# The last group's exponentials, weighted values and turning in two halves by queries over two score banks, and scores issued further up

### What is the reference?

```python
xn = layernorm(x)                                   # x: 32 x 256 x 128
q = einsum('bse,oe->bso', xn, wq) + bq
qh = q.reshape(16, b, s, 8)                         # raw reshape: 16 tokens make 256 positions of 8
attn = softmax(einsum('hbqd,hbkd->hbqk', qh, qh) / sqrt(128))
out = einsum('hbqk,hbkd->hbqd', attn, qh).reshape(b, s, 128)
attention = einsum('bse,oe->bso', out, wu) + bu
h = silu(tlin(xn, w1)) * tlin(xn, w2)               # tlin: ternary weights times a scale per output
h = gelu(tlin(h, h1)); h = gelu(tlin(h, h2))        # 512 wide
y = x + attention + tlin(h, w3)
```

### What does the change do?

The last group's exponentials are divided by queries instead of by pairs of banks: each instruction takes one half of the 256 queries over all four banks of scores. Its weighted values are computed for each half (`last_weighted_values`), the first into bank 4 and the second into bank 5, and the block's turning is done in two instructions (`turn_last`), each for one half of the queries. The last block's output lies in banks 4 and 5 instead of bank 7. Beside this TensorE's order of scores, weighted values, flips and projections is rewritten for groups 5 to 14, and VectorE's order for blocks 1 to 5.

```diff
+    def output_bank(s):
+        return bank[:, 4] if s == SUBS - 1 else sub_bank(s)
...
+            def turn_last():
+                to = o_tok[:, (SUBS - 1) % 2].rearrange("p (part x) -> p part x", part=2)
+                dve.wait_ge(sem["pv_done"], GROUPS)
+                nc.vector.transpose(to[:, 0], bank[:, 4, 0:POS]).then_inc(sem["half_turned"], 1)
+                dve.wait_ge(sem["pv_done"], GROUPS + 1)
+                both = bank[:, 4:6, POS:2 * POS].rearrange("p h (j x t) -> p j h x t", x=HALVES, t=BLOCK_TOK)[:, :, :, 0]
+                dve.wait_ge(sem["half_turned"], 1)
+                nc.vector.transpose(to[:, 1], both).then_inc(sem["o_turned"], 1)
...
-            for s in range(1, SUBS - 2):
-                turn_outputs(s)
-                if s == 3:
-                    read_worst()
-                features_out(s)
-                if s == 1:
-                    turn(6)
-                if s == 3:
-                    turn(7)
-                    raise_flag()
-                add_attention(s)
+            turn_outputs(1)
+            features_out(1)
+            add_attention(1)
+            turn(6)
+            turn_outputs(2)
+            features_out(2)
+            turn_outputs(3)
+            add_attention(2)
+            read_worst()
+            features_out(3)
+            turn(7)
+            add_attention(3)
+            raise_flag()
+            turn_outputs(4)
+            features_out(4)
+            add_attention(4)
+            turn_outputs(5)
+            features_out(5)
+            add_attention(5)
+            flag = general["flagged"](dve)
             turn_outputs(SUBS - 2)
-            flag = general["flagged"](dve)
...
+            def last_exponents(part):
+                act.wait_ge(sem["scores_done"], 2 * GROUPS)
+                act.wait_ge(sem["pv_done"], GROUPS - E_RING)
+                asked = slice(part * P, (part + 1) * P)
+                to = probs[:, (GROUPS - 1) % E_RING].rearrange("p h g (c n) -> p (h g) c n", c=CHUNKS)[:, :, :, asked]
+                nc.scalar.activation(to, bank[:, 0:QUADS].rearrange("p g (c n) -> p g c n", c=CHUNKS)[:, :, :, asked],
                                      ACT.Exp, bias=mem["shift"][:, 0:1], scale=SCORE_SCALE).then_inc(sem["exp_done"], 1)
...
+            def last_weighted_values(part):
+                s, h, n = SUBS - 1, HALVES - 1, GROUPS - 1
+                pe.wait_ge(sem["exp_done"], 2 * n + part + 1)
+                for c in range(CHUNKS):
+                    for g in range(QUADS):
+                        rows = slice(g * QUAD, (g + 1) * QUAD)
+                        to = (bank[rows, 4, 0:POS], bank[rows, 5, POS:2 * POS])[part].rearrange("p (j x t) -> p j x t", x=HALVES, t=BLOCK_TOK)
+                        last = nc.tensor.matmul(to[:, :, 1 - part], v_all[:, s, HALVES * g + h, c * HD:c * HD + QUAD],
+                                                probs[:, n % E_RING, g // 2, g % 2, c * POS + part * P:c * POS + (part + 1) * P],
+                                                start=(c == 0), stop=(c == CHUNKS - 1))
+                last.then_inc(sem["pv_done"], 1)
...
             down(1)
+            next_scores(5)
             flip_outputs(0)
-            pe.wait_ge(sem["exp_done"], 9)
-            scores(5, (0, 1))
             weighted_values(2)
+            next_scores(6)
             project(0)
             weighted_values(3)
-            for n in range(6, GROUPS - 1):
-                s, h = divmod(n, HALVES)
-                pe.wait_ge(sem["exp_done"], 2 * n - 1)
-                scores(n, (0, 1))
-                weighted_values(n - 2)
-                if n == 10:
-                    flip_worst()
-                if h == 0:
-                    flip_outputs(s - 2)
-                if h == 1:
-                    project(s - 2)
+            next_scores(7)
+            weighted_values(4)
+            flip_outputs(1)
+            next_scores(8)
+            project(1)
+            weighted_values(5)
+            next_scores(9)
+            weighted_values(6)
+            weighted_values(7)
+            flip_outputs(2)
+            next_scores(10)
+            project(2)
+            next_scores(11)
+            flip_worst()
+            flip_outputs(3)
+            weighted_values(8)
+            project(3)
+            weighted_values(9)
+            next_scores(12)
+            weighted_values(10)
+            flip_outputs(4)
+            next_scores(13)
+            project(4)
+            weighted_values(11)
+            next_scores(14)
+            weighted_values(12)
+            flip_outputs(5)
...
-            weighted_values(GROUPS - 1)
+            last_weighted_values(0)
+            last_weighted_values(1)
```

More of the change, by code:

```diff
@@ L137, in sub_bank @@
         return bank[:, 6 + s % 2]
+    def output_bank(s):
+        return bank[:, 4] if s == SUBS - 1 else sub_bank(s)
     def flip_area(s):
-        return sub_bank(s)[:, P:2 * P]
+        return output_bank(s)[:, P:2 * P]
     def project_area(s):
-        return sub_bank(s)[:, 2 * P:3 * P]
+        return output_bank(s)[:, 2 * P:3 * P]
     with nc.Block() as block:
@@ L432, in turn @@
                                     src.unsqueeze(3).broadcast_to([P, NJ, 2, 2, HD])).then_inc(sem["turned"], 1)
-            def turn_outputs(s):
-                dve.wait_ge(sem["pv_done"], HALVES * (s + 1))
-                nc.vector.transpose(o_tok[:, s % 2], sub_bank(s)).then_inc(sem["o_turned"], 1)
+            def turn_last():
[6 more added lines that the diff above has]
+                nc.vector.transpose(to[:, 1], both).then_inc(sem["o_turned"], 1)
+            def turn_outputs(s):
+                if s == SUBS - 1:
+                    turn_last()
+                else:
+                    dve.wait_ge(sem["pv_done"], HALVES * (s + 1))
+                    nc.vector.transpose(o_tok[:, s % 2], sub_bank(s)).then_inc(sem["o_turned"], 1)
                 by_head = o_tok[:, s % 2].rearrange("p (j v) -> p j v", v=QUAD)
@@ L628, in exponents @@
                                      ACT.Exp, bias=mem["shift"][:, 0:1], scale=SCORE_SCALE).then_inc(sem["exp_done"], 1)
+            def last_exponents(part):
[4 more added lines that the diff above has]
+                nc.scalar.activation(to, bank[:, 0:QUADS].rearrange("p g (c n) -> p g c n", c=CHUNKS)[:, :, :, asked],
+                                     ACT.Exp, bias=mem["shift"][:, 0:1], scale=SCORE_SCALE).then_inc(sem["exp_done"], 1)
             act.wait_ge(sem["ones_ready"], 1)
@@ L667, in _ @@
             load_table(ACT.Exp)
-            for n in range(BURST, GROUPS):
+            for n in range(BURST, GROUPS - 1):
                 for half in range(2):
                     exponents(n, half)
+            last_exponents(0)
+            last_exponents(1)
             general["scalar"](act)
@@ L807, in weighted_values @@
                         pe.wait_ge(sem["ff_added"], TILES)
-                    else:
+                    elif s < SUBS - 1:
                         pe.wait_ge(sem["attention_added"], s - 1)
@@ L812, in weighted_values @@
                         rows = slice(g * QUAD, (g + 1) * QUAD)
-                        out = sub_bank(s)[rows].rearrange("p (j t) -> p j t", j=NJ)[:, :, h * BLOCK_TOK:(h + 1) * BLOCK_TOK]
+                        out = output_bank(s)[rows].rearrange("p (j t) -> p j t", j=NJ)[:, :, h * BLOCK_TOK:(h + 1) * BLOCK_TOK]
                         last = nc.tensor.matmul(out, v_all[:, s, HALVES * g + h, c * HD:c * HD + QUAD], probs[:, n % E_RING, g // 2, g % 2, c * POS:(c + 1) * POS],
+                                                start=(c == 0), stop=(c == CHUNKS - 1))
[9 more added lines that the diff above has]
+                                                probs[:, n % E_RING, g // 2, g % 2, c * POS + part * P:c * POS + (part + 1) * P],
                                                 start=(c == 0), stop=(c == CHUNKS - 1))
@@ L826, in project, with next_scores @@
                 nc.tensor.matmul(project_area(s), mem["wu"], o_feat[:, s % 2], start=True, stop=True).then_inc(sem["projected"], 1)
+            def next_scores(n):
+                pe.wait_ge(sem["exp_done"], 2 * n - 1)
+                scores(n, (0, 1))
             pe.wait_ge(sem["zeros_set"], 1)
@@ L949, in gpsimd @@
         flag = flagged(pool)
-        pool.wait_ge(sem["pv_done"], GROUPS)
+        pool.wait_ge(sem["pv_done"], GROUPS + 1)
         with pool.If(flag != 0):
@@ L1132 @@
         "weights_judged up_done silu_done gated gated_high_done gated_low_done gated_low_pool hidden_done gelu_done high_done copied_high_done low_done down_done ff_added "
-        "scores_done exp_done pv_done o_turned o_inverted o_normed o_flipped o_copied projected attention_added "
+        "scores_done exp_done pv_done half_turned o_turned o_inverted o_normed o_flipped o_copied projected attention_added "
         "worst_ready worst_flipped flag_steps flag_ready").split()
```

### Where does the old version spend its time?

The page is one execution under the profiler, slowest core; times in us unless marked ns, Lnnn a source line. Parts: engine busy times, 40 slices in busy tenths (PEclk is TensorE's granted clock), DMA queues, the critical chain, the costliest instruction groups (busy, mean ns, idle before and its releaser), DMA issues.

```text
span 91.4 us, 1707 instructions; the slowest of 8 cores (90.2 to 91.4 us)
## 1 busy us (share of the span) xinstructions
PE 82.0 (90%) x630; PEld 54.9 (60%) x630; DVE 66.1 (72%) x134; ACT 69.4 (76%) x95; POOL 26.3 (29%) x39
## 2 busy tenths in 40 slices
PE   3998899989999999999999998989999998999430
PEld 3765477648888887768688763735454544554110
DVE  2279686899677699779999995486791797355640
ACT  6006779999986877669799599994999999997000
POOL 7043659990018985020006930000000000000000
PEclk9999999999999999999999999999999999999998
DMA  1979899300004407897205065002323006302020
GB/s 39 216 176 329 254 348 336 141 0 0 0 7 115 118 0 241 88 265 74 25 7 230 0 255 204 0 0 97 129 81 160 7 0 245 100 0 68 7 58 13
DMA packets 13357, 10.13 MB, mean 111 GB/s; under 512 B 8736, under 2 KB 10912, under 8 KB 13088
## 3 DMA queue, kind: packets, MB, share of 16 engines
q1 hardware_dynamic: 13344, 9.97, 37.5%
HBM read 4.73 MB, written 1.05 MB: 63 GB/s over the span
## 4 chain that ended last, share of the span: by engine, by line
PE 50%; ACT 20%; DVE 15%; issue 4%; DMA 4%; POOL 2%; ACTq 0%; DVEq 0%; POOLq 0%
PE bank L747 31%; ACT probs L627 14%; PE bank L814 7%; DMA rows<-in_x 4%; PE bank L792 3%; ACT probs L583 3%; POOL rstd L226 2%; DVE up_lo L354 2%; PE bank L761 2%; PE bank L699 2%; DVE stats L298 2%; DVE hf L347 2%; DVE hf L437 1%; PE bank L826 1%; ACT L547 1%
## 5 line engine op out<-in xcount | busy, mean ns | idle before, releaser
L627 ACT ACTIVATE probs<-bank,shift 128x1024 f32<-128x1024 f32 x32 | 32.6, 1130 | 2.0 <-PE bank L792 2.0
L814 PE MATMUL bank<-probs,v_all 128*32 128x256 f32 x256 | 16.9, 384 | 1.0 <-DVE y_sum L467 0.4
L747 PE MATMUL bank<-up_hi,w_hi 128*128 128x512 f32 x32 | 13.0, 406 | 0.3 <-DVE up_lo L354 0.3
L747 PE MATMUL bank<-mid_hi,w_hi 128*128 128x512 f32 x32 | 12.9, 403 | 0.0
L747 PE MATMUL bank<-up_lo,w_hi 128*128 128x512 f32 x32 | 12.5, 392 | 0.0
L747 PE MATMUL bank<-mid_lo,w_hi 128*128 128x512 f32 x32 | 12.5, 391 | 0.0
L814 PEld LDWEIGHTS bank<-probs,v_all 128*32 128x32 f32 x256 | 7.1, 109 | 6.4 <-issue 1.4
L238 POOL CAST up_hi<-hf 128x512 fp32r<-128x512 f32 x7 | 5.3, 779 | 12.7 <-ACT hf L607 12.7
L607 ACT ACTIVATE bank<-bank,small 128x512 f32<-128x512 f32 x9 | 5.9, 658 | 2.9 <-PE bank L747 2.9
L428 DVE STREAM_TRANSPOSE rows<-q_parts 128x512 f32<-128x512 f32 x7 | 7.9, 1129 | 0.0
L437 DVE STREAM_TRANSPOSE hf<-bank 128x512 f32<-128x512 f32 x8 | 5.7, 711 | 3.0 <-PE bank L814 3.0
(11 more groups left out here) (83 smaller groups left out, 136.0 us busy)
## 6 DMA issues: line engine op xcount, KB each, us to landing
raw<-in_weights SPq DMA_DIRECT2D x2, 1024.0 KB, 10.0
mid_hi<-rows SPq DMA_DIRECT2D x4, 512.0 KB, 3.2
xn_lo<-rows SPq DMA_DIRECT2D x2, 512.0 KB, 4.7
rows<-in_x SPq DMA_DIRECT2D x2, 256.0 KB, 3.4
raw<-in_weights SPq DMA_DIRECT2D x2, 256.0 KB, 8.4
y_sum<-in_xT SPq DMA_DIRECT2D x1, 512.0 KB, 9.3
kept_queries<-q_full SPq DMA_DIRECT2D x2, 256.0 KB, 2.7
xn_hi<-rows SPq DMA_DIRECT2D x1, 512.0 KB, 3.2
```

The source lines that it names most:

```text
L627: nc.scalar.activation(probs[:, n % E_RING, half].rearrange("p g m -> p (g m)"), score_slot(2 * n + half).rearrange("p g n -> p (g n)"), A ...
L747: last = nc.tensor.matmul(hidden_bank(n), w_hi[:, at + i * HID:at + i * HID + P], h[:, u, i], start=(i == 0 and part == 0), stop=(i == KB ...
L814: last = nc.tensor.matmul(out, v_all[:, s, HALVES * g + h, c * HD:c * HD + QUAD], probs[:, n % E_RING, g // 2, g % 2, c * POS:(c + 1) * PO ...
```

### What were the times without the change?

| | before |
|---|---|
| median of 3 runs (lowest to highest) | 93.44 us (92.91 to 93.57) |
| the profiled execution, and its span on the slowest core | 93.16 us, 91.4 us |
| spans of the 8 cores | 90.2 to 91.4 us |
| busy: PE, ACT, DVE, POOL | 82.0, 69.4, 66.1, 26.3 us |
| exponentials, L627 | 32 of 1.13 us each, 32.6 us |
| weighted values, L814 | 256 instructions, 16.9 us |
| chain that ended last | PE 50%, ACT 20%, DVE 15% |

### What did the forecast say?

ScalarE was taken to set the pace from the second table load to the end of the softmax. 0.5 to 0.6 us from its stands and 0.15 us at the end sum to about 0.7 us: 92.75 us, range 91.8 to 93.4 us.

### What happened to the run time?

The edit saved 1.1% of the run time.

| | before | after |
|---|---|---|
| median (lowest to highest), 4 runs each | 93.50 us (92.91 to 93.70) | 92.41 us (92.14 to 92.55) |
| ratio of the times, 95% interval | | 0.9893 (0.9867 to 0.9919) |
| profiled execution, span of the slowest core | 93.16 us, 91.4 us | 92.37 us, 90.6 us |
| start of group 2's exponentials to the end of the last addition, median of 8 cores | 33.96 us | 33.09 us |

The kernel is 1.1% faster. It is read from one profiled execution of each kernel. It became 0.87 us shorter. By the interval of the ratio the kernel gained 0.8 to 1.2 us, so that this is all that has to be explained.

A forecast was written before the change was run, and what follows sets the result against it.

The forecast's parts named there:

- Stands of ScalarE: ScalarE's waits for scores before groups 5 and 6, 1.37 us: most should go, with 0.5 to 0.6 us remaining as gain.
- the two stands before groups 5 and 6: ScalarE waits 0.17 and 1.20 us for scores; issuing those of groups 5 and 6 earlier should remove most of 1.37 us.
- a new one comes before group 12: ScalarE was expected to wait a new 0.6 us for the scores of group 12.
- The 3.2 us between the starts of the scores of groups 11 and 12: On TensorE, two weighted values, a projection and two turnings between these scores: some 3.2 us from start to start.
- Around groups 10 and 13: A further 0.2 us of ScalarE waiting for scores was expected around these groups.
- The end: After the last exponential: 0.8 us at best, but both last halves in the path (1.3 instead of 1.11), leaving 0.15 us.
- 0.65 us for each half of the weighted values: Last group's weighted values on TensorE: 128 columns instead of 256, same number of instructions, about 0.65 us, not quite half.
- The way to the other side: If 128 columns cost as much as 256, last group 2.0 us, and over 1 us stand before group 12: 94.4 us.

### Why was the prediction right on the whole and off in its parts?

The forecast was 92.75 us, in a range of 91.8 to 93.4 us; measured were 92.41 us. The sum, about 0.7 us, stands beside 0.87 us measured from group 2's exponentials to the last addition. That they are so near is partly luck, since two of its terms were off in opposite directions: what ScalarE's saved waiting would bring was put some 0.24 us too high, what the last group in halves would bring 0.27 us too low, and another 0.14 us that only both together give was not in it.

**Main cause.** The larger part of the gain is the end: the last group in halves together with one moved line, VectorE's load of the flag, took 0.42 us when made without the new order, off the 33.96 us from group 2's exponentials to the last addition. The new order of TensorE's and VectorE's calls alone took 0.31 us. The remaining 0.14 us appear only with both: with the order alone TensorE waits 0.23 us for the last exponential before the last group's weighted values, and with halves it can begin on the first half and has no such wait. That this wait is the whole of the 0.14 us is not shown: it was not tried by itself.

**Stands of ScalarE: of 1.37 us, 0.5 to 0.6 us to be gained.** A stand is time in which ScalarE waits for scores. The forecast let most of the two stands before groups 5 and 6 go. The one before group 6, 1.20 us, went; of the small one before group 5 most stayed (1.18 us from one start to the next instead of 1.26, where 1.00 is usual). That a new one comes before group 12 was right: forecast 0.6, measured 0.74 us. The 3.2 us between the starts of the scores of groups 11 and 12 measured 3.17 us. Around groups 10 and 13 0.2 us were expected; before group 10 alone it was 0.3 us. So the last exponential ends 0.31 us earlier, and the order alone gained as much: this term was too large.

**The end, 0.15 us gained.** This step failed. The forecast took 0.65 us for each half of the weighted values, over half of the 1.11 us of the whole group; the first took 0.48 us in the chain, and both together, twice as many instructions of half the columns, 1.06 us, where a whole group takes 1.07. The Trainium skill, "TensorE: Matmul & The Clock Gate", section "Step-by-step: what each phase is for", says that a matmul takes in one column of the moving operand in a cycle, so that the number of columns sets the pace of a stream; the trace agrees at 128 against 256 columns. And the forecast had both halves in the path one after the other. In fact only the first half is there: the second is computed while VectorE turns the first, and the second turning starts 0.55 us after the first. So the turning starts about half a group of weighted values earlier (0.48 instead of 1.11 us behind the start of the last group's) and ends 1.00 us after its start instead of 0.73. That makes some 0.36 of the 0.42 us that were measured. TensorE also begins the last group 0.05 us earlier, 29.78 instead of 29.83 us after the start of group 2's exponentials.

**What the forecast did not see: the flag load.** With the halves alone, in the old order of VectorE, nothing was gained: 33.96 us, as before. VectorE stood 0.40 us ahead of the first half turning, since the load of the flag into a register came between the turning of block 6 and that of block 7. Its record in the trace lasts 0.54 us. Before the change this was hidden in a wait of 0.69 us for TensorE. With only that line put back, the whole change gave 33.52 instead of 33.09 us; with only that line moved ahead, the halves alone gave 33.54 instead of 33.96 us.

**Who sets the end.** The forecast let ScalarE pace it. That holds with the order alone, where TensorE waits 0.23 us for the last exponential. With the whole change it does not: 0.84 us of exponentials of group 14 taken from ScalarE brought 0.08 us, and issuing the scores of group 12 earlier moved the stand of 0.74 us to group 13, where it was 0.96 us, and made the end 0.19 us later. The exponentials of group 13 then wait behind a chain of weighted values, the turning and division of block 4 on VectorE, its flip, and the scores that stand behind the flip. So the 0.74 us are no gain given back that moving those scores in this way would recover.

**The way to the other side** was that instructions of 128 columns cost as much as those of 256, with 94.4 us. They cost half.

### What carries over to other kernels?

When the wait that covered an engine's small bookkeeping gets shorter, look at what stands there in program order: a register load that was free in a wait of 0.69 us cost 0.4 us of a gain of 0.42 us until it was moved one call up. Splitting the last unit of work pays by what overlaps, so follow which half each engine still waits for instead of adding both. A stand of the busiest-looking engine is worth its length only if taking it away moves the end; shortening that engine's own work is a cheap test of that.

### What did the runs show of the hardware?

A load of one integer from memory into a register of VectorE, with its flag written some 8 us earlier, kept the next VectorE instruction from starting for 0.40 us after the one before it had ended; the load itself is not shown as busy, but the trace has a record of 0.54 us for it, which starts beside the instruction before it and ends 0.13 us before the next one starts. Moved ahead of a wait of 0.68 us for TensorE, it cost nothing that can be seen. The profile put those 0.40 us down to TensorE in both kernels that had them. Where the engine named cannot explain the length, the program's unlisted instructions (registers, branches) are the next place to look.

The second half turning started 0.55 to 0.56 us after the first (0.45 us long), in all kernels with the halves, also in the two where TensorE's second half had ended before the first turning began.
